# Query and key projections from float16 halves of weights and rows, with the first chunk's values projected first

### What is the reference?

```python
xn = _layernorm(x, axis=-1)
qkv = xn @ w_qkv                          # (4096, 256) @ (256, 768)
q, k, v = split into 16 heads of 16
scores = einsum('bhqd,bhkd->bhqk', q, k) / 4     # causal
out = softmax(scores) @ v @ w_out
idx = argmin(losses(mean(xn), mean(xn * xn)))    # one of 8 experts
y = ((relu(xn @ down_W[idx] + down_b[idx])) @ up_W[idx] + up_b[idx]) @ conv_W[idx].T + conv_b[idx]
x + out + xn @ base_W.T + base_b + y
```

### What does the change do?

The scaled weights of queries and keys are kept as two float16 halves (`w_parts`: the rounded value, and what is left of it), and so are the transposed rows of a chunk (`x_parts`, two slots). ScalarE writes the high half of the rows, VectorE the low half. A unit is the sum of three products, high by high, low weights by high rows, and high weights by low rows, each over two halves of the features. The value products stay as they were, but those of chunk 0 come ahead of its queries and keys. `wconv` and `wuc0` lie in `wqkv` instead of in tensors of their own.

```diff
+        w_parts = sb("w_parts", [P, 2, 2, 2 * C], F16)
+        x_parts = sb("x_parts", [P, 2, 2, 2, CH], F16)
...
-        wconv = sb("wconv", [P, 2, C])
+        wconv = wqkv[:, :, 0:C]
...
                     nc.scalar.activation(xnT[:, h, c * CH:(c + 1) * CH], tp[:, h, :], ACT.Copy,
                                          accum_out=sum1[:, h, c:c + 1]).then_inc(tp_copied, 1)
+                    wait(act, x_low, (c - 1) * 2 + h - 1)
+                    nc.scalar.activation(x_parts[:, c % 2, 0, h, :], tp[:, h, :], ACT.Copy).then_inc(x_high, 1)
+                for h in range(2):
                     wait(act, tp_squared, c * 2 + h - 1)
                     nc.scalar.activation(junk[:, h, :], tp[:, h, :], ACT.Square,
                                          accum_out=sum2[:, h, c:c + 1]).then_inc(tp_squared, 1)
...
             take_transposed(0)
             root(1)
+
+            def take_values(c):
+                for t in range(NT):
...
+            take_values(0)
             for c in range(NCH):
...
+                if c:
+                    take_values(c)
...
                 for n in range(2):
-                    link(v.tensor_scalar(wqkv[:, :, n * C:(n + 1) * C], wqkv[:, :, n * C:(n + 1) * C],
-                                         scales[:, n:n + 1], None, ALU.mult))
+                    cols = slice(n * C, (n + 1) * C)
+                    link(v.tensor_scalar(w_parts[:, 0, :, cols], wqkv[:, :, cols], scales[:, n:n + 1], None, ALU.mult))
+                    link(v.scalar_tensor_tensor(w_parts[:, 1, :, cols], wqkv[:, :, cols], scales[:, n:n + 1],
+                                                w_parts[:, 0, :, cols], op0=ALU.mult, op1=ALU.subtract))
...
+            def split_rows(c):
+                for h in range(2):
+                    dve.wait_ge(x_high, c * 2 + h + 1)
+                    v.tensor_tensor(x_parts[:, c % 2, 1, h, :], xnT[:, h, c * CH:(c + 1) * CH],
+                                    x_parts[:, c % 2, 0, h, :], ALU.subtract).then_inc(x_low, 1)
+
             layernorm(0)
             scale_weights()
+            split_rows(0)
             layernorm(1)
...
                     if u == 2 and c + 2 < NCH:
                         layernorm(c + 2)
+                    if u == 2 and c + 1 < NCH:
+                        split_rows(c + 1)
...
+            def project_values(c):
+                for t in range(NT):
...
+            pe.wait_ge(tp_copied, 2)
+            project_values(0)
             pe.wait_ge(w_scaled, 1)
             for c in range(NCH):
-                pe.wait_ge(tp_copied, c * 2 + 2)
+                pe.wait_ge(x_low, c * 2 + 2)
                 for u in range(4):
...
-                    for h in range(2):
-                        last = mm(qk_ps[:, u % 2, :], wqkv[:, h, u * P:(u + 1) * P],
-                                  xnT[:, h, c * CH:(c + 1) * CH], start=(h == 0), stop=(h == 1))
+                    products = [(h, w, x) for h in range(2) for w, x in ((0, 0), (1, 0), (0, 1))]
+                    for n, (h, w, x) in enumerate(products):
+                        last = mm(qk_ps[:, u % 2, :], w_parts[:, w, h, u * P:(u + 1) * P], x_parts[:, c % 2, x, h, :],
+                                  start=(n == 0), stop=(n == len(products) - 1))
                     last.then_inc(qk_ready, 1)
...
+                if c:
+                    pe.wait_ge(tp_copied, c * 2 + 2)
+                    project_values(c)
```

More of the change, by code:

```diff
@@ L556, in layernorm_projections @@
         wup = sb("wup", [P, 2, R + 1])
-        wconv = sb("wconv", [P, 2, C])
+        wconv = wqkv[:, :, 0:C]
         brow = sb("brow", [R + 1, C])
         bbase = sb("bbase", [R + 1, C])
-        wuc0 = sb("wuc0", [R + 1, C])
+        wuc0 = wqkv[0:R + 1, 0, C:2 * C]
         tp = ctx.enter_context(nc.psum_tensor("tp", [P, 2, CH], F32))
@@ L582, in layernorm_projections @@
         tp_squared = sem("tp_squared")
+        x_high = sem("x_high")
+        x_low = sem("x_low")
         qk_ready = sem("qk_ready")
@@ L621, in load_expert @@
                              io["up_W"][bass.ds(expert * P, P), :]).then_inc(expert_in, DMA)
-                sp.dma_start(wconv[:, :, :].rearrange("p a b -> p (a b)"),
-                             io["conv_W"][bass.ds(expert * P, P), :]).then_inc(expert_in, DMA)
+                sp.dma_start(wconv, io["conv_W"][bass.ds(expert * P, P), :].rearrange("p (a b) -> p a b", a=2))\
+                  .then_inc(expert_in, DMA)
                 sp.dma_start(brow[R:R + 1, :], io["conv_b"][bass.ds(expert, 1), :]).then_inc(expert_in, DMA)
@@ L691, in _ @@
             root(1)
+            def take_values(c):
+                for t in range(NT):
+                    act.wait_ge(v_psum, c * NT + t + 1)
+                    nc.scalar.activation(kept.v_sb[:, c * NT + t, :, 0:D],
+                                         vb_ps[:, t % 4, 0:C].rearrange("p (h d) -> p h d", d=D),
+                                         ACT.Copy).then_inc(v_staged, 1)
+            take_values(0)
             for c in range(NCH):
@@ L814, in _ @@
             dve.wait_ge(wuc_psum, 1)
-            link(v.tensor_tensor(wuc0[:, :], tp[0:R + 1, 1, 0:C], brow[:, :], ALU.add))
-            v.tensor_tensor(wuc[:, :], wuc0[:, :], bbase[:, :], ALU.add).then_inc(wuc_ready, 1)
+            link(v.tensor_tensor(wuc0, tp[0:R + 1, 1, 0:C], brow[:, :], ALU.add))
+            v.tensor_tensor(wuc[:, :], wuc0, bbase[:, :], ALU.add).then_inc(wuc_ready, 1)
         @block.tensor
@@ L845, in _ @@
             transpose(0)
+            def project_values(c):
+                for t in range(NT):
+                    wait(pe, v_staged, c * NT + t - 3)
+                    at = c * CH + t * P
+                    for h in range(2):
+                        last = mm(vb_ps[:, t, 0:C], xnT[:, h, at:at + P], wqkv[:, h, 2 * C:3 * C],
+                                  start=(h == 0), stop=(h == 1))
+                    last.then_inc(v_psum, 1)
+            pe.wait_ge(tp_copied, 2)
+            project_values(0)
             pe.wait_ge(w_scaled, 1)
             for c in range(NCH):
-                pe.wait_ge(tp_copied, c * 2 + 2)
+                pe.wait_ge(x_low, c * 2 + 2)
                 for u in range(4):
```

### What does the profiler show before the change?

One profiled execution on the slowest core, in us unless ns is written; L12 is line 12 of the kernel. 1 busy time (PEld: TensorE's weight loads), 2 busy tenths in 40 slices (PEclk: granted clock), 3 DMA queues, 4 the chain that ended last, 5 costly groups with the idle time before them and its releaser, 6 DMA issues.

```text
span 1567.7 us, 38813 instructions
## 1 busy us (share of the span) xinstructions
PE 1472.5 (94%) x15058; PEld 529.6 (34%) x15058; DVE 1377.7 (88%) x1693; ACT 1244.5 (79%) x2496; POOL 125.2 (8%) x197
## 2 busy tenths in 40 slices
PE   6989899999999999999999999999999999999887
PEld 3655234422222323232223233232332333333423
DVE  6538998989999999989999989999999999998822
ACT  4542885369898989889898888899888998888784
POOL 0002102200000000000000000000000000000122
PEclk9999999989999999999999999999999999999998
DMA  4996001210000000010000000000000000100000
GB/s 143 187 202 136 13 14 53 68 60 1 7 2 7 2 7 7 2 34 1 7 7 2 7 29 7 7 8 2 17 24 7 7 2 10 33 10 7 29 2 28
DMA packets 50176, 46.89 MB, mean 30 GB/s; under 512 B 7494, under 2 KB 49608, under 8 KB 49992
## 3 DMA queue, kind: packets, MB, share of 16 engines
q1 hardware_dynamic: 48762, 43.28, 11.2%
q10 hardware_dynamic: 1234, 1.13, 0.2%
HBM read 27.35 MB, written 16.78 MB: 28 GB/s over the span
## 4 chain that ended last, share of the span: by engine, by line
PE 75%; DVE 9%; ACT 5%; issue 3%; POOL 0%; POOLq 0%; ACTq 0%; DVEq 0%
PE acc L1066 33%; PE s L1008 19%; PE s L1033 18%; DVE maxes L1173 7%; ACT probs L1107 5%; PE s L1047 2%; PE s L1023 2%; PE s L1014 1%; PE s L1049 1%; PE s L1039 1%; DVE mrows L1205 0%; DVE o_t L1211 0%; DVE late L1222 0%; POOL probs L1144 0%; DVE mparts L1199 0%
## 5 line engine op out<-in xcount | busy, mean ns | idle before, releaser
L1107 ACT ACTIVATE probs<-s 128x512 f32<-128x512 f32 (+3 forms) x2304 | 1168.5, 559 | 183.3 <-PE s L1033 126.3
L1173 DVE TENSOR_REDUCE maxes<-s 128x2 f32<-128x1024 f32 (+3 forms) x1152 | 1225.1, 1125 | 57.8 <-PE s L1014 30.2
L1066 PE MATMUL acc<-probs,v_sb 128*17 128x256 f32 (+2 forms) x8704 | 654.0, 381 | 0.5
L1033 PE MATMUL s<-q_st,k_st 50*128 50x512 f16 (+3 forms) x2304 | 429.7, 369 | 47.9 <-ACT probs L1107 45.2
L1008 PE MATMUL s<-k_st,q_st 48*128 48x512 f16 (+3 forms) x2304 | 427.5, 369 | 21.7 <-DVE maxes L1173 14.9
L1008 PEld LDWEIGHTS s<-k_st,q_st 48*128 48x128 f16 x2304 | 118.1, 93 | 407.5 <-issue 402.4
L1066 PEld LDWEIGHTS acc<-probs,v_sb 128*17 128x17 f32 x8704 | 155.1, 96 | 255.0 <-issue 206.8
L1033 PEld LDWEIGHTS s<-q_st,k_st 50*128 50x128 f16 x2304 | 111.8, 93 | 270.5 <-ACT probs L1107 239.8
L1144 POOL TENSOR_SCALAR_AFFINE_SELECT probs<-probs 128x512 f32<-128x512 f32 x128 | 81.4, 636 | 979.3 <-ACT probs L1107 979.3
L1014 PE MATMUL s<-mask,ident_b 64*128 64x128 bf16 x1024 | 71.7, 215 | 0.0
L857 PE MATMUL qk_ps<-late,wqkv 128*128 128x512 f32 x128 | 61.6, 626 | 4.7 <-DVE stage L811 3.5
(11 more groups left out here) (81 smaller groups left out, 322.4 us busy)
## 6 DMA issues: line engine op xcount, KB each, us to landing
qk_parts<-stage SPq DMA_DIRECT2D x32, 256.0 KB, 4.0
k_st<-qk_parts SPq DMA_DIRECT2D x48, 128.0 KB, 5.8
q_st<-qk_parts SPq DMA_DIRECT2D x144, 32.0 KB
x_sb<-in_x SPq DMA_DIRECT2D x8, 512.0 KB, 8.4
x_again<-in_x SPq DMA_DIRECT2D x32, 128.0 KB, 2.2
rest_scratch<-feed SPq DMA_DIRECT2D x32, 128.0 KB, 1.7
late<-rest_scratch SPq DMA_DIRECT2D x8, 512.0 KB, 3.8
out<-late SPq DMA_DIRECT2D x32, 128.0 KB, 1.7
```

What stands on the lines that cost most here:

```text
L1033: mm(s2[:, (b + par) % SCORE_BANKS, q0:CH], k_at(SM, par, 2 * g + r, kc * CH + i * P, P), q_at(SM, par, n, r, q0, CH - q0), start=True, st ...
L1066: last = mm(acc[32 * j:32 * j + VW, a:b], v_sb[:, kc * NT + i, g * J + j, :], probs[:, mu % PROBS, j, a:b], start=(pos == 0 and a == q0), ...
L1107: nc.scalar.activation(probs[:, mu % PROBS, j, q0:CH], s2[:, b % SCORE_BANKS, q0:CH], ACT.Exp, scale=scale).then_inc(drained, 1)
L1173: v.tensor_reduce(out=dst, in_=s1[:, slot:slot + 2, 0:n], axis=AX.X, op=ALU.max).then_inc(s1_read, 1)
```

### What were the times without the change?

| | us |
|---|---|
| median of 3 runs | 1569.42 |
| lowest and highest | 1568.51, 1570.71 |
| the profiled execution: time | 1569.48 |
| the profiled execution: span | 1567.7 |
| first query products of chunk 1, 2, 3 begin | 30.15, 41.35, 52.55 |
| first product of the attention stage begins | 117.64 |

### What happened to the run time?

Run time stayed within half a per cent, up by 0.35%.

The kernel became slower. The median of nine runs after the change was 1576.75 us (1571.33 to 1578.55), against 1568.59 us (1567.77 to 1570.71) before; the ratio of the runs on record is 1.0035, with a 95% interval of 1.0022 to 1.0048, or 3.5 to 7.5 us. The two medians alone lie 8.2 us apart (1.0052); this text goes by the ratio and its interval. The profiled execution took 1576.75 us, with a span of 1574.7 us.

The account below looks back on a forecast made before the run. A chain through ScalarE and VectorE was to hold the first stage's period near 11.3 us; +3.3, +0 to 2.5 and +0.7, less 1 to 2.5, gave about +3.5 us: 1572.8 us, range 1567.5 to 1577.5.

Parts of the forecast that it names:

- Products cost less and the period doesn't fall: First stage: a unit takes 1.3 us against 1.8, but a longer chain keeps a chunk's period at about 11.3 us.
- The start: Chunks 0 and 1: early values and two more weight passes put queries near 22 us, chunk 1 near 33.5, +3.3 us.
- TensorE's clock: Before chunk 1: TensorE idles 5 us, and a fall of its granted clock adds up to 2.5 us.
- Five chunks at +0.7 together: First stage: the period of about 11.3 us instead of 11.2 adds 0.7 us for five chunks.
- The gain of 1 to 2.5 us in chunk 6 and the tail: End of first stage: chunk 6, without a layernorm, and the tail gain some 1 to 2.5 us together.
- +3.5 us, handed to the attention stage whole: End of first stage: the terms sum to about +3.5 us, passed on whole to the attention stage.
- The other way, with the row splits hidden and an end near 1565: First stage: period falls to 9.9 us over six chunks, 8 us less; faster by over 0.2% was given 0.14.

Follow-up runs that it names:

- later series: Kernels after and before the change, both unaltered, profiled and timed again with its own runs of the kernel before: ratio 1.0030 for after, 1.0005 for before beside itself.
- first pair: The first profiles of the kernels before and after the change, both unaltered: spans 1567.7 us before and 1574.7 us after.
- second pair: The repeated profiles of both unaltered kernels: spans 1573.6 us after the change and 1568.8 us before.

### Why was the prediction right, and what it missed?

It forecast a slower kernel, by 3 to 4 us, at 1572.8 us in a range of 1567.5 to 1577.5; measured were 1576.75 us, near the upper end, a ratio of 1.0035 and in a later series 1.0030, that is 4.7 to 5.5 us.

The main cause: the row split that the change adds lies on VectorE's chain from one chunk to the next, square root, normalised rows, row split, low part, and that chain holds the period at 11.16 us, as long as TensorE needed before (11.20). So TensorE's saving in the products turns into idle time, and what the change adds once at the start, 4 to 6 us by chunk 2, is never earned back. The run that moved only the row split to GpSimd shows it: the period fell to 10.25 us, attention began at 117.58 us instead of 121.39, and the kernel took as long as before the change (ratio 1.0006, 0.9992 to 1.0020). Of the 4.95 us by which its chunk 5 began earlier, 2.29 came from the shorter periods and 2.66 from the start, where the gap before chunk 1 was shorter (4.03 us instead of 4.94) and its first units less slowed (4.09 us instead of 5.21).

- *Products cost less and the period doesn't fall.* Right. Twelve float16 products took 2.75 us, 0.23 each (0.22 was estimated), and TensorE was busy 9.67 us a chunk (9.9), but the period was 11.16 where 11.3 was said.
- *The start.* Right in its parts: queries at 22.48 us (22 forecast), chunk 1 at 33.64 (33.5). The run with the halves but the values behind the units still began its queries at 18.65 us instead of 16.65, waiting for weight passes and row split; so the halves have a price at the start too, which the prediction counted under the early values.
- *TensorE's clock.* Up to 2.5 us were added for a fall of the clock in the gap before chunk 1. Right. After 4.94 us without a product the first units of chunk 1 took 5.21 us instead of 2.75, 2.5 us of loss. Filling the gap with useless products held the granted clock at 1.00 instead of 0.66 and gave the 2.5 us back. The Trainium skill, in "TensorE: Matmul & The Clock Gate", section "HAM oscillation — how this bites in real kernels", tells the same of a TensorE that waits between groups of products and starts the next group at half rate; this trace agrees, 5.21 us against 2.75.
- *Five chunks at +0.7 together.* Too much: from chunk 2 to chunk 5 after took 33.48 us and before 33.59. The gain of 1 to 2.5 us in chunk 6 and the tail was right: chunk 6 took 9.50 us instead of 11.19, and from chunk 7 to the attention stage it was 14.55 us instead of 15.02, in spite of a wait for the expert's rows that grew from 0.28 to 1.83 us.
- *+3.5 us, handed to the attention stage whole.* The term that was mis-sized. The stage ended 3.75 us later in the first pair of profiles and 6.7 us in the second, where the chunk that waits for its stores took 17.74 us after the change and only 13.99 before; at an accumulator near 1524 us it was 3.57 and 4.66. Six of eight profiles did hand their delay on whole (1406.0 to 1406.4 us from there to the accumulator), two lost 2 to 3 us on the way. The first pair's end at +7.0 holds 3.4 us of a lower granted clock in the last stretch (0.82 against 0.88) that did not recur: 44.8 against 44.65 us in the second pair.
- *The other way, with the row splits hidden and an end near 1565.* After the change they were not hidden. Put on GpSimd they did give a shorter period, 10.25 us and not 9.9, but not an end 8 us earlier: the late start and a ScalarE wait of 8.06 us for stores remained, and attention began as before the change.

The early values alone, in the kernel with float32 products, cost 3.15 us at chunk 2 and nothing measurable at the end (ratio 0.9997, 0.9975 to 1.0019). The halves alone gave 1.0021 (1.0004 to 1.0038), though attention began as before; in the profiled execution TensorE then ran attention's first 20 us at 0.50 of its clock. Why there is open, and so is how far such falls, rather than the later start, make up the loss in the runs without a profile. The mean granted clock of each run narrows it: in the later series it averaged 0.986 after the change and 0.988 before, and among runs of one kernel 0.001 less went with some 1.2 us more (an estimate, by a straight line through all runs), so about half of the 5.2 us between the averages goes with the clock. Part of that is the first stage's own: over the first 120 us the granted clock was 0.94 in both profiles after the change, 0.97 and 1.00 in those of before.

### What carries over to other kernels?

Before making an engine's work cheaper, follow the longest chain through the *other* engines from one stage of the loop to the next, with the helper passes that the cheaper form needs: if that chain is as long as the engine's work was, the saving only becomes idle time, and a helper pass is best put on an engine that is free. Work pulled ahead of a loop is taken from where it covered somebody's wait; look at what the engine will then have to do there, and whether its clock falls in the gap that is left.

### What did the runs show of the hardware?

In this kernel a GpSimd subtraction held up a tiny VectorE instruction. With the row split on GpSimd, the timeline of chunk 2 reads:

```profile
49.12 2.27 POOL L729 TENSOR_TENSOR x_parts<-late,x_parts 128x512 f16<-128x512 f32 x2 [7.97 <-ACT x_parts L690]
50.05 0.38 DVE L756 BATCH_NORM_AGGREGATE mv<-stats 128x2 f32<-128x6 f32 x4
50.46 0.95 DVE L758 TENSOR_SCALAR var<-mv 128x4 f32<-128x4 f32 x1
```

The addition of four numbers a partition took 0.95 us where it took 0.17 after the change, and ended at 51.41, just after GpSimd's second subtraction at 51.39. In six of the eight chunks it took 0.84 to 0.96 us, in the other two 0.17, while the instructions around it kept their times. The Trainium skill, in "SBUF — State Buffer", section "SBUF: two separate sides", describes a port pair that GpSimd and some kinds of VectorE instructions share as an exclusive lock, the one that starts later waiting until the other's instruction is done; the times here agree with that.

The span of one kernel also goes with where TensorE's clock falls: of two profiles of the kernel before, one entered attention 1.76 us earlier, at a granted clock of 1.00 in its first ten microseconds there against 0.70, but 20 to 50 us in it had 0.83 against 1.00, took its first accumulator 1.71 us later (191.12 against 189.41), and near 1524 us the two stood 0.13 us apart.
